# Reordering the drain between attention and experts: three GELUs ahead of the last two softmaxes, gates after both choices, two outputs in banks of their own

### What does this kernel compute?

```python
# x: (32, 750, 128) -> 92 windows of 16 frames, stride 8
h = layernorm(gelu(win @ W + b)) * gamma + beta
# attention, 8 heads of 64
q, k, v = rms_norm(layernorm(h)) @ w_qkv + b_qkv
a_cum = exp(cumsum(log(clip(sigmoid(x @ w_a + b_a), 1e-10, 1))))
sim = (q * SCALE * a_cum) @ (k / max(a_cum, 1e-8)).T      # causal mask: 0, no softmax
h = h + (sim @ v) @ w_out + b_out
# experts
xt = layernorm(h)
probs = softmax(xt @ router_w.T + router_b)               # 16 experts
topk_p, topk_i = top_k(probs, 2)                          # gates are the two probabilities
for e in range(16):
    out += (gelu(xt @ w1[e].T + b1[e]) @ w2[e].T + b2[e]) * gate[e]
h = h + out
```

### What was edited?

The edits act in or near the drain:

- ScalarE: the GELUs of blocks 0, 1 and 2 go ahead of the exponentials of sets 6 and 7, which follow each other; the table of GELU is loaded earlier, then the one of Exp, then that of GELU again. It also copies the early block table out of PSUM, which VectorE did.
- VectorE: `choose` is split. For sets 6 and 7 the marks, running counts and places don't wait for the exponential; the gates of both sets are written together after `choose(7)` and `weigh(1)`.
- TensorE: the attention output of the last unit goes to bank 4 and the output projection of the last set to bank 7, so that waits for the copy of unit 30 and for rows of set 6 go away; the blocks are interleaved in another order.
- `shifted` and `expd` get two buffers; some semaphores are replaced by VectorE's own counter.

```diff
...
-                pe.wait_ge(h2_done, GROUPS if s == GROUPS - 2 else s + 1)
+                pe.wait_ge(h2_done, s + 1)
...
-            def attend(m):
+            def attend(m, dst):
...
-                if m > 0:
+                if 0 < m < UNITS - 1:
                     pe.wait_ge(oT_done, m)
...
-            def project_out(s):
+            def project_out(s, dst):
...
-                if s > 0:
-                    pe.wait_ge(xmT_done, min(s, GROUPS - 2))
-                if s == GROUPS - 1:
-                    pe.wait_ge(h2_done, s)
+                if 0 < s < GROUPS - 1:
+                    pe.wait_ge(xmT_done, s)
...
             score(UNITS - 1)
-            attend(UNITS - 2)
-            attend(UNITS - 1)
+            attend(UNITS - 2, bank[2])
+            attend(UNITS - 1, bank[4])
             pe.wait_ge(e_done, UNITS)
             turn_block(0)
-            project_out(GROUPS - 1)
+            project_out(GROUPS - 1, bank[7])
             pe.wait_ge(experts_in, 48)
             pe.wait_ge(qT_done, UNITS)
             turn_block(1)
             hidden(0)
             turn_rows(GROUPS - 2)
+            hidden(1)
             route(GROUPS - 2, bank[3][:, MOST * TILE:])
-            hidden(1)
+            turn_block(2)
+            outputs(0)
+            hidden(2)
             pe.wait_ge(logits_done, GROUPS - 1)
             turn_rows(GROUPS - 1)
-            pe.wait_ge(oT_done, UNITS)
             rank(GROUPS - 2)
+            turn_block(3)
+            outputs(1)
             route(GROUPS - 1, bank[3][:, MOST * TILE:])
-            turn_block(2)
+            block_step(3)
             rank(GROUPS - 1)
-            outputs(0)
-            for j in range(2, 5):
+            for j in range(4, 6):
                 block_step(j)
             pe.wait_ge(blk_at_done, 2)
             find_blocks(bank[3])
-            for j in range(5, BLOCKS + 1):
+            for j in range(6, BLOCKS + 1):
                 block_step(j)
...
+            def keep_early():
+
+                act.wait_ge(table_ps, 1)
+                act.activation(early_row[:], bank[5][0:1, 0:128], ACT.Copy).then_inc(table_done, 1)
+                act.activation(early_packed[:], bank[5][0:1, 128:256], ACT.Copy).then_inc(packed_done, 1)
...
+                if n == UNITS - 1:
+                    keep_early()
...
-            for m in range(UNITS - 3, UNITS):
-                copy_out(m)
+            copy_out(UNITS - 3)
+            act.preload_act_table_set("gelu_and_others")
+            copy_out(UNITS - 2)
+            copy_out(UNITS - 1)
             norm_rows(GROUPS - 2)
             copy_turned(GROUPS - 2)
+            act.wait_ge(packed_done, 1)
+            gelu_block(0)
             copy_rows(GROUPS - 2)
-            exp_logits(GROUPS - 2)
             norm_rows(GROUPS - 1)
+            gelu_block(1)
             copy_turned(GROUPS - 1)
             copy_ranks(GROUPS - 2)
             copy_rows(GROUPS - 1)
+            gelu_block(2)
+            act.preload_act_table_set("natural_log_exp_and_others")
+            exp_logits(GROUPS - 2)
             exp_logits(GROUPS - 1)
             act.preload_act_table_set("gelu_and_others")
-            act.wait_ge(packed_done, 1)
-            gelu_block(0)
             copy_ranks(GROUPS - 1)
-            for j in range(1, BLOCKS):
+            for j in range(3, BLOCKS):
                 gelu_block(j)
...
+            def sum_exps(s):
+
+                n = len(tiles(s))
+                dve.wait_ge(exp_done, s + 1)
+                dve.tensor_reduce(exp_sum[:, 0:n], expd[s % 2][:, 0:n, 0:EXPERTS], AX_X, ALU.add).then_inc(dve_own, own("sum"))
+
+            def turn_sums(s):
+
+                n = len(tiles(s))
+                dve.wait_ge(dve_own, own_at["sum"])
+                dve.reciprocal(exp_rec[:, 0:n], exp_sum[:, 0:n]).then_inc(dve_own, own("rec"))
+
+            def write_gates(s):
+
+                n = len(tiles(s))
+                dve.wait_ge(dve_own, own_at["rec"])
+                dve.tensor_tensor(xm[s % XM][:, :, 0:n, D + 1], expd[s % 2][:, 0:n, EXPERTS:EXPERTS + 2].rearrange("p k t -> p t k"),
+                                  exp_rec[:, 0:n].unsqueeze(1).to_broadcast([128, 2, n]), ALU.mult).then_inc(gates_done, 1)
+
+            def choose(s, with_gates):
...
+                if with_gates:
+                    sum_exps(s)
...
+                if with_gates:
+                    turn_sums(s)
...
+                if with_gates:
+                    write_gates(s)
...
             residual(GROUPS - 1)
             prepare(1)
             best_experts(GROUPS - 2)
-            choose(GROUPS - 2)
+            choose(GROUPS - 2, False)
+            prepare(2)
+            weigh(0)
             place_rows(GROUPS - 2)
+            prepare(3)
             best_experts(GROUPS - 1)
-            choose(GROUPS - 1)
-            prepare(2)
+            choose(GROUPS - 1, False)
+            weigh(1)
+            for s in range(GROUPS - 2, GROUPS):
+                sum_exps(s)
+                turn_sums(s)
+                write_gates(s)
             place_rows(GROUPS - 1)
             tails()
-            weigh(0)
-            block_step(2)
+            prepare(4)
+            weigh(2)
             count_late()
-            block_step(3)
+            prepare(5)
+            weigh(3)
             find_late()
-            block_step(4)
             prepare(6)
-            keep_table(1, bank[3], blk_row, packed)
             weigh(4)
-            for j in range(6, BLOCKS + 1):
+            prepare(7)
+            keep_late()
+            weigh(5)
+            for j in range(7, BLOCKS + 1):
                 block_step(j)
...
```

More of the change, by code:

```diff
@@ L252, in build @@
         logits = sb("logits", [128, MOST, EXPERTS], stack=phase_2)
-        shifted = sb("shifted", [128, MOST, EXPERTS + 2], stack=phase_2)
-        expd = sb("expd", [128, MOST, EXPERTS + 2], stack=phase_2)
+        shifted = [sb(f"shifted{u}", [128, MOST, EXPERTS + 2], stack=phase_2) for u in range(2)]
+        expd = [sb(f"expd{u}", [128, MOST, EXPERTS + 2], stack=phase_2) for u in range(2)]
         exp_sum = sb("exp_sum", [128, MOST], stack=phase_2)
@@ L331, in build @@
         ones_done = sem("ones_done")
-        picks_done = sem("picks_done")
-        restart_done = sem("restart_done")
         pad_done = sem("pad_done")
@@ L342, in build @@
         e_done = sem("e_done")
-        log_start_done = sem("log_start_done")
         clip_done = sem("clip_done")
@@ L377, in build @@
         placed_done = sem("placed_done")
-        marked_done = sem("marked_done")
         scattered = [sem(f"scattered{u}") for u in range(XM)]
         h_out = sem("h_out")
-        tail_f_done = sem("tail_f_done")
         tail_done = sem("tail_done")
@@ L794, in attend @@
                         h0 = (2 * (m % CHUNKS) + hd) * DH
-                        mm = pe.matmul(bank[2][hd * DH:(hd + 1) * DH, t], v[m // CHUNKS % 2][:, b, h0:h0 + DH],
+                        mm = pe.matmul(dst[hd * DH:(hd + 1) * DH, t], v[m // CHUNKS % 2][:, b, h0:h0 + DH],
                                        attnT[m % 2][:, hd, t], start=True, stop=True)
                 mm.then_inc(av_done, 1)
-            def project_out(s):
+            def project_out(s, dst):
                 pe.wait_ge(oT_done, (s + 1) * CHUNKS)
@@ L811, in project_out @@
                     for i in range(CHUNKS):
-                        mm = pe.matmul(bank[3][:, tile_cols(k)], oT[:, i, first:first + TILE], ow[:, i * D:(i + 1) * D], start=i == 0,
+                        mm = pe.matmul(dst[:, tile_cols(k)], oT[:, i, first:first + TILE], ow[:, i * D:(i + 1) * D], start=i == 0,
                                        stop=i == CHUNKS - 1)
@@ L847, in unit @@
                 if has_unit(n - 2):
-                    attend(n - 2)
+                    attend(n - 2, bank[2])
                 if c == 2 and has_set(g - 1):
-                    project_out(g - 1)
+                    project_out(g - 1, bank[3])
                 if n == UNITS - 2:
@@ L1064, in copy_out @@
                 for a, first, size in in_ring(m // CHUNKS * GT, GT):
-                    ins = act.activation(oT[:, m % CHUNKS, first:first + size], bank[2][:, a:a + size], ACT.Copy)
+                    ins = act.activation(oT[:, m % CHUNKS, first:first + size], bank[4 if m == UNITS - 1 else 2][:, a:a + size], ACT.Copy)
                 ins.then_inc(oT_done, 1)
@@ L1082, in exp_logits @@
                 act.wait_ge(shifted_done, s + 1)
-                act.activation(expd[:, 0:k, :], shifted[:, 0:k, :], ACT.Exp).then_inc(exp_done, 1)
+                act.activation(expd[s % 2][:, 0:k, :], shifted[s % 2][:, 0:k, :], ACT.Exp).then_inc(exp_done, 1)
+            def keep_early():
+                act.wait_ge(table_ps, 1)
+                act.activation(early_row[:], bank[5][0:1, 0:128], ACT.Copy).then_inc(table_done, 1)
+                act.activation(early_packed[:], bank[5][0:1, 128:256], ACT.Copy).then_inc(packed_done, 1)
             def norm_rows(s):
```

(52 more changed lines are left out.)

### What did one profiled run look like?

How to read it: one execution, slowest core, us unless ns; L and a number is a source line. 1 busy time by engine, 2 the same in 40 slices (tenths; PEclk the granted TensorE clock), 3 DMA queues, 4 the chain that set the end, 5 groups by cost and what they waited for, 6 DMA issues and landing times. The chain is left out here.

```text
span 419.8 us, 10129 instructions
## 1 busy us (share of the span) xinstructions
PE 374.3 (89%) x3207; PEld 334.4 (80%) x3207; DVE 289.9 (69%) x917; ACT 232.6 (55%) x596; POOL 156.2 (37%) x187
## 2 busy tenths in 40 slices
PE   8999999987999989898989898779998899999900
PEld 8999999756787868686868687669998899999900
DVE  4768888668758678786869697667665556556525
ACT  4656674687738384656555643354555465655600
POOL 0154334222010050433425163577644354554510
PEclk9999999999999999999999998869999999999965
DMA  7998400001990000100001011422633332210048
GB/s 264 388 341 333 156 2 2 5 23 50 439 401 28 20 27 2 37 22 29 31 21 40 19 40 40 96 83 71 228 97 91 81 94 74 63 47 27 9 138 293
DMA packets 24783, 44.64 MB, mean 106 GB/s; under 512 B 4231, under 2 KB 17450, under 8 KB 24092
## 3 DMA queue, kind: packets, MB, share of 16 engines
q1 hardware_dynamic: 19980, 35.55, 24.8%
q0 software_dynamic: 3456, 6.16, 4.5%
q10 hardware_dynamic: 1296, 2.29, 1.5%
HBM read 33.74 MB, written 11.22 MB: 107 GB/s over the span
## 5 line engine op out<-in xcount | busy, mean ns | idle before, releaser
L1127 ACT ACTIVATE hT<-bank,col 128x128 f32<-128x128 f32 x244 | 69.5, 368 | 54.5 <-PE bank L874 54.5
L1708 POOL DMA_INDIRECT results<-yg,xb x61 | 60.7, 995 | 55.1 <-DVE yg L1572 52.5
L885 PE MATMUL sim<-w_all,hT 128*128 x488 | 66.2, 279 | 1.3 <-ACT hT L1127 1.3
L874 PE MATMUL bank<-xbT,w_blk 128*128 128x128 f32 x488 | 66.3, 279 | 0.7 <-DVE xbT L1563 0.7
L874 PEld LDWEIGHTS bank<-xbT,w_blk 128*128 128x128 f32 x488 | 60.1, 194 | 2.6 <-DVE xbT L1563 2.6
L885 PEld LDWEIGHTS sim<-w_all,hT 128*128 128x128 f32 x488 | 60.5, 195 | 1.6 <-issue 1.6
L1679 POOL DMA_INDIRECT sorted_rows<-xm,place_u x46 | 45.7, 993 | 40.2 <-DVE place_u L1422 27.9
L1570 DVE TENSOR_TENSOR yb<-sim,b_all 128x128 f32<-128x128 f32 x61 | 17.8, 291 | 43.7 <-PE sim L885 41.3
L1327 DVE TENSOR_TENSOR_SCAN log_sum<-log_growth,const 128x372 f32<-128x372 f32 x32 | 30.3, 945 | 25.3 <-ACT log_growth L1025 25.3
L631 PE MATMUL bank<-x_hi,tw_hi 128*128 128x368 f32 x128 | 44.3, 346 | 0.0
L633 PE MATMUL bank<-x_hi,tw_lo 128*128 128x368 f32 x128 | 42.6, 333 | 0.0
(11 more groups left out here) (191 smaller groups left out, 769.9 us busy)
## 6 DMA issues: line engine op xcount, KB each, us to landing
x_raw<-x_dram SPq DMA_DIRECT2D x14, 744.0 KB, 11.9
w_all<-w_dram SPq DMA_DIRECT2D x2, 4096.0 KB, 18.5
xb<-sorted_rows SPq DMA_DIRECT2D x61, 65.0 KB, 1.8
x_raw<-x_dram SPq DMA_DIRECT2D x4, 372.0 KB, 5.8
h_run<-h_rows SPq DMA_DIRECT2D x1, 1472.0 KB, 7.4
h_rows<-h_all SPq DMA_DIRECT2D x7, 192.0 KB, 2.0
y<-results SPq DMA_DIRECT2D x5, 256.0 KB, 6.0
y<-results ACTq DMA_DIRECT2D x5, 256.0 KB, 7.2
```

Of the source, the lines that this page charges most:

```text
L874: mm = pe.matmul(bank[4 + j % 2][:, f * BLOCK:(f + 1) * BLOCK], w1_blk[j % 2][:, f * 128:(f + 1) * 128], xbT[j % 2][:], start=True, stop=True)
L885: mm = pe.matmul(bank[6 + j % 2][:, 0:D], hT[j % 2][:, f * BLOCK:(f + 1) * BLOCK], w2_all[:, bass.ds(e * FF + f * D, D)], start=f == 0, st ...
L1127: ins = act.activation(hT[j % 2][:, f * BLOCK:(f + 1) * BLOCK], bank[4 + j % 2][:, f * BLOCK:(f + 1) * BLOCK], ACT.Gelu, bias=b1_all[:, ba ...
L1708: pool.indirect_dma_start(results, bass.IndirectOffsetOnAxis(ap=xb[slot_of(j)][:, D:D + 1].bitcast(U32), axis=0), yg[slot_of(j)][:], None, ...
```

### How fast was the old version?

| what | value |
| --- | --- |
| median of three runs | 421.6 us |
| profiled execution: its own time, its span | 421.61 us, 419.8 us |
| TensorE matmul busy | 374.3 us (89%) |
| VectorE, ScalarE, GpSimd busy | 289.9, 232.6, 156.2 us |
| mean granted TensorE clock | 0.964 |
| 255 to 260 us: PE busy, granted clock | 3.47 of 5 us, 0.96 |
| 260 to 265 us | 5.00 of 5 us, 0.70 |
| 265 to 270 us | 2.97 of 5 us, 0.98 |
| 270 to 275 us | 2.34 of 5 us, 0.50 |
| 275 to 280 us | 4.27 of 5 us, 0.50 |
| 280 to 285 us | 4.29 of 5 us, 0.99 |
| 310 to 350 us | 37.15 of 40 us, 1.00 |

### What happened to the run time?

The edit cost 2.0% of the run time.

The changed kernel took 428.38 us, the median of four runs (428.31 to 430.3), against 421.1 us for the kernel before on the same chips (419.2 to 422.56): a ratio of 1.020, 95% interval 1.0152 to 1.0248. It is slower: by 7.3 us between the medians, by 2.0% by the ratio. The profiled execution took 428.39 us with a span of 426.6 us.

A forecast was written before the change was run, and what follows sets the result against it. The end was taken to be bound by the late-block loads on SyncE, which begin after the last scatter of sets 6 and 7: 421.6 + 2.7 (later scatters) + 0.3 (clock) = 424.6 us, range 421 to 428.

The forecast's parts named there:

- what sets the end: Late-block loads on SyncE, blocks 13 to 26, begin after the last scatter; the end moves with the start of the scatters.
- why the scatters are late: On VectorE, set 6's gates are written only after both choices and the second weighting; first scatter 274.3 us, before 271.58.
- the estimated start of set 7 on VectorE: VectorE starts set 7 perhaps 1.5 us earlier, at 270.5 us: output projection sooner, one softmax wait less.
- the later start of the scatters: On GpSimd, the first scatter of set 6 starts at 274.3 us, 2.7 us later than 271.58.
- What comes behind that start: On VectorE: 2.2 us for set 7 without its gates, about 0.8 for the weighting, 0.6 for set 6's gates.
- TensorE some 8 us ahead by block 7: In the drain, GELUs of blocks 0 to 2 go earlier and fill TensorE's idle time: some 8 us ahead by block 7.
- nothing wins part of the delay back: Behind the scatters, nothing wins back the 2.7 us of later start, so it counts in full at the end.
- my sum: The forecast time: 421.6 + 2.7 for the later scatters + 0.3 for the clock = 424.6 us.
- The few tenths added for a starved TensorE: Among the late blocks, a TensorE starved for longer may lose clock for a while: 0.3 us added.

The follow-up runs named there:

- seven kernels: The kernel before, the changed kernel, and five variants: scatter held back, gates early, block 2 behind, both edits, and before with the two banks alone (421.16 us, ratio 1.003).
- the variant that kept the clock: The changed kernel with TensorE's first product of block 2 moved behind the turning of set 7's rows and the ranking of set 6: 427.42 us, ratio 1.0187.

### Why was the prediction right in its mechanism and wrong in its size?

The forecast was 424.6 us in a range of 421 to 428, slower by a little, with a chance of 0.32 for a loss of over 1%; measured were 428.38 us against 421.1, slower by 2.0%.

**The main cause.** GpSimd scatters the rows of the last two sets later, and the end of the kernel hangs on these scatters. The first scatter of set 6 started at 281.89 us in place of 271.58, as it waited for the gates of set 6. That is 10.3 us later, of which the execution was already 1.1 us late when it came into the drain. When the kernel before got one added wait that held this scatter back to 282.74 us, and nothing else was touched, it took 428.75 us against 419.97: the whole loss from one late start.

**Right: what sets the end.** The forecast said that TensorE's work in the drain isn't what counts, since blocks 13 and on can be loaded only after the last scatter, and the loads of blocks 13 to 26 are a procession of their own on SyncE. In seven kernels whose first scatter of set 6 lay between 271.6 and 282.7 us, the span ended 91.9 to 93.4 us after the load of block 26 was issued. TensorE waited 8.1 us for rows of late blocks after the change, 2.9 us before.

**Right in kind: why the scatters are late.** A scatter needs places and gates. The gates of set 6 used to be written in its own choice; now they follow all of VectorE's work on set 7 and the weighting of block 1. In the changed kernel the places were ready at 275.23 us and the gates at 281.12. What the forecast left out is that the exponential of set 6 had moved as well: it stands behind three GELUs and a table load on ScalarE and ended at 277.45, so with VectorE's order alone mended the gates would still have come over 2 us after the places. With the softmax of both sets replaced by a copy, so that the gates could be written early, and all else in the new order, the kernel took 422.72 us against 419.97 for the kernel before: 1.3 of the 2.0% came back. This variant mends both orders at once and drops two table loads, so how the 1.3% divide between them is not shown.

**Wrong: the estimated start of set 7 on VectorE.** The forecast put it at 270.5 us, 1.5 us sooner than before; it was 277.29 us. This is the term that was mis-sized: 2.7 us were forecast for the later start of the scatters, and 10.3 us were measured (9.2 counted from the same step of VectorE ahead of the drain). What comes behind that start was sized well: from the logits of set 7 to the gates of set 6 it took 3.8 us, where the forecast had 3.6. I followed the chain of set 7 from engine to engine and didn't ask what each engine's program puts ahead of it. On TensorE the first product of block 2 now stands ahead of the turning of set 7's rows. That product needs a copy which VectorE makes only after it has chosen the experts of set 6. So TensorE idled 2.45 us, with the rows of set 7 ready at 268.15 and turned at 272.97. An output of block 1 then stood ahead of their router's products too, and the half clock that followed stretched the next steps: eight matmuls of an output took 1.91 us against 1.06, the router's products 1.30 against 0.74 in the variant that kept the clock. (The kernel before was at half clock from 270 to 280 us as well, so this is no difference between the two.) With that product moved behind set 7, the rows were turned at 268.58 and the scatter started 3.3 us sooner, at 278.56 us; its places were ready 6.2 us before that. The kernel's own gain by this edit alone isn't settled: 427.42 us, ratio 1.0187 with an interval of 1.0114 to 1.0259.

**Gates and TensorE's order together account for the loss.** With early gates and the product moved the kernel took 421.47 us against 421.24 before (ratio 1.0009, interval 0.9973 to 1.0044). Early gates alone leave 0.73%, and the move takes that remainder away, because the places of set 6 then no longer wait behind block 2 either: counted from the last scan of the early count, a step of VectorE's ahead of the drain, the scatter started after 31.6 us with the early gates alone, after 29.2 with both, 28.9 in the kernel before and 38.1 in the changed one. In this order two thirds of the loss go with the gates and a third with TensorE's order. The split depends on the order: made by itself, the move brought the scatter 3.4 us forward, and the time went from 2.0% to 1.9% above the kernel before, which the runs can't tell from no gain.

**Wrong: TensorE some 8 us ahead by block 7.** It was 1.6 us behind (291.67 against 290.05 us). Blocks 2 and 3 were begun 6.8 and 3.5 us sooner, but block 4 at about the same time: its copy on VectorE stands behind the choice of set 7, both gates, places and tails (TensorE waited 1.94 us for it, until 283.33). The GELUs drawn forward only moved the wait.

**Wrong: that nothing wins part of the delay back.** The forecast added the later start in full, as 2.7 us. The load of block 26 moved by 7.5 us where the first scatter moved by 10.3, since the 3.1 us for which the load of block 18 waited for a result in the kernel before went away. What takes that wait away was not isolated; with the scatter alone held back, 1.9 us of such a wait is left. The true start of the scatters would have given 421.6 + 10.3 + 0.3 = 432.2 us in my sum, 3.8 us more than measured, so the two errors partly cancelled.

**The clock.** The few tenths added for a starved TensorE weren't needed. Between 320 and 335 us it was busy 2.98 to 3.73 of every 5 us, and the granted clock stayed at 1.00. That holds for this execution: with the first product of block 2 moved behind set 7, the clock was 0.66 from 325 to 330 us.

**The tables.** ScalarE now loads three tables in the drain in place of one, each in 1.28 us, two of them around the exponentials (275.91 and 278.48 us). In VectorE's new order they don't hold the gates back: the exponentials end at 277.45 and 278.46, and VectorE asks for them only at 280.51 and 281.04. The Trainium skill, "ScalarE: Activation LUTs", section "What ACT_TABLE_LOAD costs", gives 1283 ns for the load, which this trace matches, and some 1380 ns more for a drain at a switch; here the load starts at 275.91, right behind a GELU that ends at 275.89, and the exponential at 277.20, right behind the load, so no such addition is seen beside it.

### What carries over to other kernels?

Where a late stage can't begin before the last of some transfers, follow what these transfers wait for, and let each go as soon as its own data are there: here the first set's scatters stood for 6 us with their places ready, for gates whose exponential was late on one engine and whose last steps were put behind the next set's work on another. When work is drawn forward into an engine's idle time, list for each moved piece what it waits for and what stands behind it in the same program; a filler that waits itself holds up the urgent piece behind it. A cheap proof of what sets the end is to add one wait to the old kernel that brings the suspected event to its new time, and nothing else.

### What did the runs show of the hardware that was not expected?

In these rows TensorE's granted clock doesn't go with its busy time in the same stretch; it is low behind some of the longer idle times. After the 2.45 us idle until 271.10 us it was at 0.55 from 270 to 275 and 0.50 from 275 to 280 us, with TensorE busy for 3.90 and 5.00 of 5 us. With block 2 moved behind set 7, the longest idle times from 262 to 275 us were 1.40 and 1.23 us, and the clock was 1.00 through 275. It was still 1.00 from 275 to 280 us, where TensorE was busy for 1.52 of 5 us only, and 0.66 in the 5 us after that, which follow an idle time of 2.81 us until 280.00. The windows of that kernel (us, then busy time of PE, PEld, DVE, ACT and POOL, granted clock, DMA share, GB/s):

```profile
265.00:270.00 5.00, 3.11 (x26) 2.88 (x26) 2.97 (x21) 4.19 (x14) 3.96 (x7) 1.00 0.38 93
270.00:275.00 5.00, 4.18 (x37) 4.01 (x38) 3.73 (x21) 3.01 (x7) 0.13 (x1) 1.00 0.39 109
275.00:280.00 5.00, 1.52 (x13) 1.04 (x12) 4.55 (x27) 3.06 (x9) 1.13 (x2) 1.00 0.00 0
280.00:285.00 5.00, 5.00 (x30) 5.00 (x31) 4.01 (x24) 1.25 (x5) 3.78 (x5) 0.66 0.17 55
```

The same kernel shows the fall once more among the late blocks. TensorE waited 2.18 us for rows there, until 325.20, the clock was 0.66 from 325 to 330 us, and eight matmuls took 1.94 and 1.84 us in place of 1.06. It waited for rows again at 331.39, so this is not seen to move the end. A wait of about this length doesn't always cost the clock: with only the scatter held back, TensorE waited 2.16 us until 327.97, and the clock was 1.00 throughout. What tells the two apart isn't shown.

The time from the issue of the last scatter to the first late load wasn't fixed either: 3.15 to 3.62 us in six of the kernels and 4.6 us in the changed one (295.90 to 300.48). In the changed kernel that last scatter took 3.7 us from its issue to landing, in the other six 2.3 to 2.5, and this makes up about 1 us of the changed kernel's later loads. Why it landed late isn't known.
